# Reordering the end of the attention passes: transposes and an up product ahead of the last output product

**Profiler page.** The page is one execution under the profiler, slowest core; times in us unless marked ns, Lnnn a source line. Parts: engine busy times, 40 slices in busy tenths (PEclk is TensorE's granted clock), DMA queues, the critical chain, the costliest instruction groups (busy, mean ns, idle before and its releaser), DMA issues.

```text
span 198.7 us, 5235 instructions
## 1 busy us (share of the span) xinstructions
PE 179.3 (90%) x2052; PEld 137.8 (69%) x2052; DVE 130.0 (65%) x350; ACT 106.1 (53%) x211; POOL 119.5 (60%) x156
## 2 busy tenths in 40 slices
PE   7999899989999999999988899988899999995770
PEld 5787665877759877588765698977766658873550
DVE  5878786596843748446485489589568568881530
ACT  4448695073951839508394547866836555235000
POOL 1022888998899378970077396885312205767973
PEclk9999999999999999999999999999999999999797
DMA  5999510191019200260300003032303030020002
GB/s 158 309 359 364 207 68 3 14 322 42 0 26 343 107 0 0 32 232 0 107 0 3 3 0 106 26 112 76 107 0 109 0 106 2 26 61 21 0 30 78
DMA packets 12113, 17.68 MB, mean 89 GB/s; under 512 B 1192, under 2 KB 9512, under 8 KB 12096
## 3 DMA queue, kind: packets, MB, share of 16 engines
q1 hardware_dynamic: 11200, 15.77, 24.0%
q0 software_dynamic: 608, 1.58, 2.5%
q10 hardware_dynamic: 288, 0.12, 0.3%
HBM read 11.17 MB, written 4.72 MB: 80 GB/s over the span
## 4 chain that ended last, share of the span: by engine, by line
PE 51%; DVE 19%; POOL 10%; ACT 6%; issue 6%; DMA 5%; SPq 1%; DVEq 0%; POOLq 0%; ACTq 0%
PE bank L368 10%; PE bank L370 8%; PE bank L369 8%; PE bank L425 4%; PE bank L445 4%; DVE at L1331 4%; PE bank L450 3%; DMA xs<-in_x 3%; PE bank L434 3%; PE bank L382 2%; PE bank L417 2%; DVE ctx_lo L1015 2%; DVE xnT_lo L1015 2%; POOL out L1596 2%; DVE at L1147 1%
## 5 line engine op out<-in xcount | busy, mean ns | idle before, releaser
L783 ACT ACTIVATE kf<-bank 128x512 f32<-128x512 f32 x24 | 12.6, 600 | 9.2 <-PE bank L417 9.2
L789 ACT ACTIVATE qf<-bank,cols_sb 128x512 f32<-128x512 f32 x24 | 14.7, 688 | 5.0 <-PE bank L425 5.0
L1438 POOL TENSOR_TENSOR ews_lo<-ew_st,ews_hi 128x512 fp32r<-128x512 f32 x12 | 15.1, 1290 | 1.3 <-ACT ews_hi L800 0.8
L1331 DVE SCALAR_TENSOR_TENSOR at<-bank,oh,at 128x256 f32<-128x256 f32 x28 | 13.5, 484 | 2.8 <-PE bank L370 1.4
L1424 POOL TENSOR_SCALAR xn<-xs,nm_cur,rs_cur 128x256 f32<-128x256 f32 x8 | 5.3, 677 | 15.4 <-PE bank L382 15.4
L368 PE MATMUL bank<-ews_hi,kT_hi 128*128 128x512 f32 x32 | 13.6, 426 | 0.2 <-DVE kT_lo L1015 0.2
L370 PE MATMUL bank<-ews_lo,kT_hi 128*128 128x512 f32 x32 | 12.7, 396 | 0.0
L369 PE MATMUL bank<-ews_hi,kT_lo 128*128 128x512 f32 x32 | 12.6, 395 | 0.0
L772 ACT ACTIVATE ctx_hi<-at 128x512 fp32r<-128x512 f32 x8 | 4.6, 623 | 15.0 <-DVE at L1147 15.0
L1512 POOL TENSOR_TENSOR ctx_lo<-kTf,ctx_hi 128x512 fp32r<-128x512 f32 x4 | 5.2, 1300 | 9.8 <-ACT ctx_hi L894 9.8
L368 PE MATMUL bank<-wo_hi,ctx_hi 128*128 128x256 f32 x32 | 9.4, 294 | 1.6 <-DVE ctx_lo L1015 1.6
(11 more groups left out here) (244 smaller groups left out, 608.4 us busy)
## 6 DMA issues: line engine op xcount, KB each, us to landing
ew_st<-in_ew SPq DMA_DIRECT2D x4, 768.0 KB, 4.7
scratch_x<-xs SPq DMA_DIRECT2D x4, 512.0 KB, 4.2
out<-kf SPq DMA_DIRECT2D x4, 512.0 KB, 3.0
ctx_sb<-in_ctx_t SPq DMA_DIRECT2D x3, 512.0 KB, 6.5
xs<-in_x SPq DMA_DIRECT2D x1, 1536.0 KB, 12.3
x_cur<-xs SPq DMA_DIRECT2D x3, 512.0 KB, 6.8
ctx_sb<-in_ctx_t SPq DMA_DIRECT2D x2, 256.0 KB, 4.5
xs<-in_x SPq DMA_DIRECT2D x1, 512.0 KB, 6.4
```

Source lines behind the costliest of these rows:

```text
L783: act.activation(kf_flat[:, j * 512:j * 512 + 512], bank[2 + g][:], ACT.Relu).then_inc(kf_act, 1)
L789: act.activation(qf[:, j, :], bank[2 + g][:], ACT.Relu, bias=col(C_BF)).then_inc(qf_act, 1)
L1331: last = dve.scalar_tensor_tensor(acc, halves(bank[j])[:, r, :], oh[:, t, u:u + 1], addend, ALU.mult, ALU.add)
L1438: pool.tensor_tensor(ew2[1][:, b * ECB + n, :], ew_st[:, n, :], ew2[0][:, b * ECB + n, :].bitcast(F32), ALU.subtract).then_inc(ew_lo, 1)
```

**Starting point.**

| what | value |
|---|---|
| median of 3 runs | 201.82 us (201.25 to 202.32) |
| the profiled execution's own time | 200.5 us |
| its span | 198.7 us |
| PE (TensorE) busy | 179.3 us, 90% |
| DVE (VectorE) busy | 130.0 us, 65% |
| ACT (ScalarE) busy | 106.1 us, 53% |
| POOL (GpSimd) busy | 119.5 us, 60% |
| chain that ended last, shares | PE 51%, DVE 19%, POOL 10%, ACT 6%, issue 6%, DMA 5% |
| mean granted TensorE clock | 0.986 |

**Task.**

```python
x = x + tanh(g_xattn[0]) * attention(layernorm(x), ctx, ctx, ...)   # 4 batches of 512 rows, 256 columns
x = x + tanh(g_ffn[0])   * ffn(layernorm(x), index_b, index_t, ...)

# attention: 16 heads of 16, 64 features each
qf, kf = relu(q @ Wf + bf), relu(k @ Wf + bf)
kv  = einsum('bshf,bshd->bhfd', kf, v)
out = einsum('bshf,bhfd->bshd', qf, kv) / (einsum('bshf,bhf->bsh', qf, kf.sum(1)) + EPS)
return out @ Wo + bo

# ffn: shared part for all rows, one of 8 experts for 512 indexed rows
sh = ln(silu(x @ sw1.T + sb1) * (x @ sw2.T + sb2)); shared_out = sh @ sw3.T + sb3
z  = ln(silu(h1) * h2); final = shared_out.at[rows].set(shared_w * shared_out[rows] + expert_w * expert_out)
```

**Change tried.** TensorE makes the transposes of NB+1 before the last denominators, the first half of batch 1's up product and the transposes of NB+2 before the last output product, and four fill products where there were ten. The low halves of NB+1 are made by VectorE from PSUM, no longer by GpSimd from an SBUF copy, which ScalarE no longer writes. VectorE makes the lows of NB+2 and the first half of batch 1's gate product before the last residual. In all passes ScalarE evacuates the second group of query features before it splits the expert weights.

```diff
--- before.py
+++ after.py
@@ -390,7 +390,7 @@
                     pe.wait_ge(xn_ready, 4 * n + 4)
                 for k in range(KD):
                     if last_batch:
-                        pe.wait_ge(rows_lo_ready, 1 + k)
+                        pe.wait_ge(rows_lo_ready, KD + 1 + k)
                     elif waits:
                         pe.wait_ge(xnT_hi, 2 * n - 1 + k)
                     transposes(xn, into[k], k, pe_xt)
@@ -570,12 +570,9 @@
                         last = mm3(dst, cut(ffn_rows2[b], ALL, k, tok(t)), cut(sw12_2, ALL, k), False, k == KD - 1)
                 last.then_inc(pe_h, 1)
 
-            def up_again(b):
-                if b < 2:
-                    pe.wait_ge(xnT_ready, 2 * NB + 2 * b + 2)
-                else:
-                    pe.wait_ge(rows_lo_ready, KD * (b - 1))
-                for n in range(2):
+            def up_again(b, ns=(0, 1)):
+                pe.wait_ge(rows_lo_ready, KD * b)
+                for n in ns:
                     pe.wait_ge(hz_ready, 2 * b - 1 + n)
                     ffn_up(b, n)
 
@@ -607,15 +604,18 @@
             pe.wait_ge(parts, 5)
             pe.wait_ge(xnT_ready, 2 * NB + 2)
             ffn_up(0, 0)
+            pe.wait_ge(kvd_ready, 4 * NB)
+            rows_t(NB + 1, False, (bank[1], bank[0]))
             num_den(NB - 1)
             ffn_up(0, 1)
             spread(NB - 1)
-            rows_t(NB + 1, True, (bank[0], bank[1]))
+            up_again(1, (0,))
+            pe.wait_ge(rows_lo_ready, KD)
+            rows_t(NB + 2, False, (bank[0], bank[1]))
             pe.wait_ge(at_ready, T * NB)
-            keep_busy(10)
+            keep_busy(4)
             out_proj(NB - 1, (bank[2], bank[3]))
-            rows_t(NB + 2, True, (bank[0], bank[1]))
-            up_again(1)
+            up_again(1, (1,))
             z_t(0)
             up_again(2)
             ffn_down(0, 2)
@@ -842,23 +842,23 @@
                 next_hi(b, 1)
                 if not first:
                     key_value_copy(b)
+                query_relu(b, 1, range(PG))
                 expert_hi(b)
-                query_relu(b, 1, range(PG))
 
             attention(0, True)
             with act.Fori(1, NB) as b:
                 attention(b, False)
 
 
-            def rows_hi(n):
+            def rows_hi(n, src=(bank[0], bank[1])):
                 for k in range(KD):
                     act.wait_ge(pe_xt, 2 * n + 1 + k)
-                    act.activation(ffn_rows2[n - NB][0][:, k, :], bank[k][:], ACT.Copy).then_inc(xnT_hi, 1)
+                    act.activation(ffn_rows2[n - NB][0][:, k, :], src[k][:], ACT.Copy).then_inc(xnT_hi, 1)
 
             def gate_sigmoid(b, n, first=False):
                 act.wait_ge(pe_h, 2 * b + 1 + n)
                 if not first:
-                    act.wait_ge(hz_ready, 2 * b)
+                    act.wait_ge(hz_ready, 2 * b - 1 + n)
                 act.activation(sg[:, 2 * n:2 * n + 2, :], halves(bank[6 + n])[:, :, 0:H], ACT.Sigmoid).then_inc(sg_ready, 1)
 
             def z_norm(b):
@@ -895,6 +895,7 @@
 
             act.wait_ge(tanh_ready, 1)
             gate_sigmoid(0, 0, True)
+            rows_hi(NB + 1, (bank[1], bank[0]))
             num_copies(NB - 1)
             gate_sigmoid(0, 1, True)
             act.wait_ge(parts, 10)
@@ -902,9 +903,8 @@
                .then_inc(pair_ready, 1)
             for c in range(KD):
                 output_hi(NB - 1, c)
-            rows_evac(NB + 1, xnT_ready, 2 * NB + 1, dst=kT2)
+            gate_sigmoid(1, 0)
             rows_hi(NB + 2)
-            gate_sigmoid(1, 0)
             z_norm(0)
             gate_sigmoid(1, 1)
             z_evac(0)
@@ -1244,11 +1244,11 @@
                 dve.sem_inc(held, 1)
                 stats(lambda t: hz2[b % 2][:, t, :], st3, mv3[:, b * T:b * T + T, :], T, st3_ready, mv3_ready, b + 1, True)
 
-            def rows_lo(n):
+            def rows_lo(n, src=(bank[0], bank[1])):
                 for k in range(KD):
                     dve.wait_ge(xnT_hi, 2 * n + 1 + k)
                     rows2 = ffn_rows2[n - NB]
-                    low(rows2[1][:, k, :], bank[k][:], rows2[0][:, k, :], rows_lo_ready)
+                    low(rows2[1][:, k, :], src[k][:], rows2[0][:, k, :], rows_lo_ready)
 
             def shared_out(b, first_bank, ns=(0, 1)):
                 for n in ns:
@@ -1260,14 +1260,16 @@
 
             denominators(NB - 1)
             swiglu(0, (0,))
+            rows_lo(NB + 1, (bank[1], bank[0]))
             normalise(NB - 1)
             output_lo(NB - 1)
             swiglu(0, (1,))
             swiglu_stats(0)
+            rows_lo(NB + 2)
+            swiglu(1, (0,))
             residual(NB - 1, (bank[2], bank[3]))
             x1_stats(NB - 1)
-            rows_lo(NB + 2)
-            swiglu(1)
+            swiglu(1, (1,))
             swiglu_stats(1)
             swiglu(2)
             swiglu_stats(2)
@@ -1511,10 +1513,6 @@
                     pool.wait_ge(pe_y, 2 * b - 2)
                 pool.tensor_tensor(zT2[b % 2][1], z_full[b % 2], zT2[b % 2][0].bitcast(F32), ALU.subtract).then_inc(zT_ready, 1)
 
-            def rows_low(n):
-                for m in range(KD):
-                    low(ffn_rows2[n - NB], m, n, xnT_hi, xnT_ready)
-
             def gather_x1(t):
                 pool.indirect_dma_start(xg[:, t, :], None, scratch_x1, bass.IndirectOffsetOnAxis(ap=gidx[:, t:t + 1], axis=0))\
                     .then_inc(xg_in, 16)
@@ -1527,7 +1525,6 @@
             expert_lo(NB - 1)
             norm_prepare(NB + 2)
             norm_x1(NB + 2)
-            rows_low(NB + 1)
             rs3_pow(0)
             norm_prepare(NB + 3)
             pool.wait_ge(cur_ready, 4 * NB)
```

**After the run.** The edit cost 0.8% of the run time.

The changed kernel is slower, by 0.8%. Its ratio to the kernel before is 1.008 (95% interval 1.0044 to 1.0115; medians 204.58 and 202.32 us, 20 executions each). The ratio is that of the means of the executions within 1.5% of the fastest of their kernel, 204.06 and 202.45 us, so the difference is 1.6 us and not that of the medians. The profiled execution took 203.0 us, with a span of 200.8 us against 198.7 us: the two profiles differ by 2.1 us, more than the two kernels do in the mean.

What follows compares the result with a forecast made beforehand. The prediction took one chain over all engines, from the last output product through x1 and the gathers, to bound the kernel. Its terms, +2.0 - 0.2 = +1.8 us, gave 203.6 us, between 201.7 and 204.9.

Steps and rivals of the forecast that it cites:

- Which path ends last: End of attention passes to expert stage: output product, residual, x1 store, four gathers, norm, transposes end last, not TensorE.
- the store: Store of the last x1: takes 4.2 us, from about 118.7 to 122.9 us, before the first gather at 123.31.
- x1 about 2 us late: Last residual on VectorE: lows of NB+2 (1.29 us) and half a gate product (about 0.8) come first, +2.0 us.
- VectorE's order as the only cause: VectorE before the last residual: its new order makes x1 about 2 us later, whatever TensorE does.
- GpSimd's norm in time: GpSimd's x norm for NB+2 should be ready for TensorE's new transposes, as queries are evacuated ahead of the expert split.
- 0.5 to 1: TensorE's last output product: it starts about 0.5 to 1 us late.
- 0.2 us back at the low of z: GpSimd between the first and last gathers: about 0.2 us comes back where it had waited for z.
- Nothing lost behind the gathers: From the last gather to the experts: nothing has slack, so the delay passes on; the sum adds no further term there.
- The way to the other side: TensorE sets the time, gathers have slack, filling its 1.21 us gap gains: 201.82 - 1.2 = 200.6 us; chance of faster 0.13.

**Why the prediction was right, and where it was not.**

The changed kernel takes 1.008 times the time of the kernel before (interval 1.0044 to 1.0115), about 1.6 us more; 203.6 us, or 1.8 us more, had been forecast. The main cause is that x1 of the last batch is complete and stored 1.32 us later (120.19 instead of 118.87 us), since other work was put ahead of it on two engines: the transposes of batch NB+2 on TensorE, and the low halves of NB+2 with half a gate product of batch 1 on VectorE. With that work put back behind it on TensorE and VectorE, all else of the change left in, the ratio was 0.9979 (0.9944 to 1.0014).

**Which path ends last: right, but for the store.** The forecast followed x1, its store, four gathers on GpSimd, their statistics and the transposes of the gathered rows, and not TensorE's busy time. The trace after has this path: first gather +1.32 us, last gather +1.18, transposes of the gathered rows +1.64. Between x1 and the first gather it does not go over the store. The forecast took 4.2 us for that, the median of the four stores; the last one landed after 2.9 us, at 121.8 us in the kernel before, and the first gather came at 123.31, behind the statistics of x1 and the preparation of its norm on GpSimd, which ended at 122.68. Both start at the same residual, so the sum was not hurt by it. By this trace a faster store would gain nothing.

**x1 about 2 us late: right mechanism, too large.** It came out at 1.3 us. The lows and half the gate product did take the 2.00 us (116.59 to 118.59). But VectorE came to them 0.41 us earlier (116.59 where it had been 117.00), because the denominators started 0.47 us earlier, a gain the sum left out. It comes from ScalarE's new order, which writes the query features they need from 101.74 instead of 102.52 us. And the two residuals, which in the kernel before had a short wait for TensorE between them (117.00 to 118.66), ran back to back in 1.40 us, 0.26 less. 2.00 - 0.41 - 0.26 = 1.33.

**VectorE's order as the only cause, and GpSimd's norm in time: this step failed.** The prediction said that x1 would be late by VectorE's order "whatever TensorE does", and that GpSimd's norm for NB+2 would come in time for the new transposes. The first half of that holds: with TensorE's wait taken away x1 was still late. But the norm came late, and TensorE's delay is a second cause: TensorE waited 2.29 us for that norm. ScalarE's new order delays the high halves of the expert weights, so GpSimd's expert lows start at 105.79 instead of 102.70 us, and its norm ends at 114.57. The output product started at 115.97 instead of 114.69, 1.3 us late where 0.5 to 1 had been said. That alone is enough to hold x1 back. With VectorE's order alone put back (the residual ahead of the lows of NB+2 and the half gate product), the first gather, counted from the start of GpSimd's last norm inside the passes, came only 0.08 us earlier than in the changed kernel, and the ratio to the kernel before was 1.0095. With ScalarE's order alone put back (the expert split ahead of the second group of query features), TensorE's wait vanished and the first gather came 0.34 us later, ratio 1.0111. With both put back, it came 1.39 us earlier, ratio 1.0008. The forecast of the time was good because either delay gives about the same, and delays side by side don't add.

**0.2 us back at the low of z: right.** The last gather is 1.18 us later and the first 1.32, so 0.14 us came back.

**Nothing lost behind the gathers: missed.** The sum ended with the last gather. In the two profiles 0.5 us came on top because the last gather landed after 3.23 us instead of 2.75, and another 0.5 us at the last products, where TensorE ran at half clock for longer. The landing took from 2.75 to 3.75 us in the seven profiles read for it, with and without the change (2.76 with more fills, 3.75 with both orders put back at a ratio of 1.0008). It was longest, 3.56 to 3.75, in the three with VectorE's order put back, but 2.75 in the kernel before, which has that order too; what sets it stays open. And with NB+2's work put back both are there without a loss: the last gather landed after 3.58 us, and the last products ran at half clock for 5 us (186.0 to 191.3), at a ratio of 0.9979. So it is not shown that these two belong to the change; the one that surely does is x1.

**The way to the other side** was that TensorE sets the time and filling its gap of 1.21 us is a gain. The gap was filled, and that gained nothing. With the orders of ScalarE and VectorE both put back and the gap still filled, the denominators started 5.25 us after GpSimd's norm and the first gather came after 23.50 us, against 5.25 and 23.52 before the change. The gap lasted until ScalarE had written the query features, so other work fits into it but doesn't shorten it. What did gain was ScalarE's new order: with it, and NB+2's work put back, the denominators started after 4.83 us and the first gather came after 23.16. In the whole time this can't be told from nothing (0.9979, interval 0.9944 to 1.0014).

**The clock** was not in the prediction, and it is the rival that the profile after suggests: the granted clock was 0.85 from 120 to 130 us, where it had been 1.00. With 34 more fill products it stayed at 1.00 there and the first gather didn't move (24.90 against 24.89 us after GpSimd's norm), though the clock then fell to 0.83 from 140 to 150 us instead; with both orders put back it was 0.83 from 120 to 130 us, and no time was lost (ratio 1.0008).

**What to carry to other kernels.**

When an idle engine is given the next batch's work ahead of the last output of this one, ask of each engine in turn whether that work needs something later than the output does; here it did on TensorE (GpSimd's norm) and it displaced the output on VectorE. When undoing one part of a change gives nothing back, the cause is not cleared yet: undo the parts in pairs, since two delays side by side hide each other. A reordering on an engine with slack (ScalarE here) has to be followed to who waits for what it now writes later, and to who gains from what it writes earlier: here it cost GpSimd's norm 3 us and gave the denominators 0.4 us. And before an idle gap is filled, ask what ends it: work put into it is done for free, but the gap's end stays where it was. Last, a row that counts several transfers gives their median; the one on the path has its own duration (2.9 us here, where the median was 4.2).

**What the runs showed of the hardware.**

One of the four GpSimd operations of the norm for NB+2 took nearly three times as long as the others. The norm's instructions in the changed kernel (min, median, max in ns):

```profile
L1426 POOL TENSOR_SCALAR xn<-xs,nm_cur,rs_cur x4: 552/553/1501, 111.5 to 113.1; 128x256 f32<-128x256 f32 x4
```

With ScalarE's order put back:

```profile
L1426 POOL TENSOR_SCALAR xn<-xs,nm_cur,rs_cur x4: 557/558/559, 109.2 to 110.8; 128x256 f32<-128x256 f32 x4
```

The slow one started at 113.1 us in the changed kernel, while VectorE subtracted two SBUF tensors (the lows of the attention output, 112.86 to 114.2 us). At 109 to 111 us, with ScalarE's order put back, where one of VectorE's operands came from PSUM, all four took 0.56 us. The kernel before has the same slow one, 1544 ns, beside the same subtraction. The difference, 0.95 us, is part of TensorE's wait of 2.29 us. The Trainium skill, SBUF — State Buffer, section "SBUF: two separate sides", says that a VectorE operation with two SBUF inputs and a GpSimd operation that reads SBUF exclude each other for a whole instruction. The trace agrees in kind, with 1.50 us against 0.55; no run here separates this from another reason for the overlap.

The granted clock went down after TensorE's waits of about 2 us in some places and not in others: it stayed at 1.00 from 115 to 120 us behind a wait of 2.28 us in one profile, and was 0.66 in the same stretch behind a wait of 2.31 us in another of the same kernel (both with VectorE's order put back; the second took 207.63 us, the first 203.82). The Trainium skill, TensorE: Matmul & The Clock Gate, section "What's actually happening", says that the number of products that run at the lower clock at the start differs between runs of the same kernel. The traces agree in kind, with a difference behind a wait in place of the start.
